# Two-part signal for the softmax division, low-rank product first in the last MLP slice, and reordered masking and rounding at the boundary of four tiles

## What was changed

The large multiplication of the division signals by itself, and TensorE waits for the second only ahead of the two transposes that read it. In the last of the eight slices the low-rank product is issued ahead of the two down halves and has a semaphore of its own, `s_ad`, for which `own_adapter` waits. At the boundary ScalarE's `high_z` moves ahead of `heads_t`, and VectorE's `own_adapter` and `rest_z` move ahead of `add_attention`, while `next_query` goes behind `rest_x`.

```diff
-        s_out = sem("s_out")
+        s_out, s_ad = sem("s_out"), sem("s_ad")
...
                         act.wait_ge(s_u, NF * M + NF)
                         high_x(t, 0, SQ - 1)
+                        high_z(M, 2)
                         heads_t(k)
                         if S < NSUP - 1:
                             keys_t(k + 1)
                         act.wait_ge(s_x3, k + 1)
                         high_x(k, SQ - 1, 1)
-                        high_z(M, 2)
...
-                v.tensor_tensor(pe[:, :, 0:P], pe[:, :, 0:P], inv.broadcast_to([P, 2 * QB, P]), ALU.mult)
+                v.tensor_tensor(pe[:, :, 0:P], pe[:, :, 0:P], inv.broadcast_to([P, 2 * QB, P]), ALU.mult).then_inc(s_pr, 1)
                 v.tensor_tensor(PR1[:]...).then_inc(s_pr, 1)
...
                 if j < 2:
                     dve.wait_ge(s_la, 2 * M + j + 1)
                 else:
-                    dve.wait_ge(s_dn, NF * M + NF)
+                    dve.wait_ge(s_ad, M + 1)
...
                     else:
+                        own_adapter(M, 2)
                         rest_x(t, 0, SQ - 1, 2 * S + 1)
+                        rest_z(M, 2)
+                        add_attention(k)
+                        rest_x(k, SQ - 1, 1, 2 * S + 2)
                         next_query(k + 2)
-                        add_attention(k)
-                        own_adapter(M, 2)
-                        rest_x(k, SQ - 1, 1, 2 * S + 2)
-                        rest_z(M, 2)
...
             def probs_t(k):
-                pe.wait_ge(s_pr, k + 1)
+                pe.wait_ge(s_pr, 2 * k + 1)
...
+                pe.wait_ge(s_pr, 2 * k + 2)
                 for gp in range(2):
                     m = tr(ring(k, 0)[...], PR1[:, gp, :, :]...)
                 m.then_inc(s_ptp, 1)
...
+                def adapter():
+                    return mm3(PS[:, 4, :], W_F + FCOLS * f + F_AD, HH[f % 2][:], HR[f % 2][:], f == 0, f == NF - 1)
+
+                if f == NF - 1:
+                    adapter().then_inc(s_ad, 1)
                 for h in range(2):
-                    mm3(PS[:, 2 + h, :], W_F + FCOLS * f + F_D + P * h, HH[f % 2][:], HR[f % 2][:], f == 0, False)
-                mm3(PS[:, 4, :], W_F + FCOLS * f + F_AD, HH[f % 2][:], HR[f % 2][:], f == 0, f == NF - 1).then_inc(s_dn, 1)
+                    m = mm3(PS[:, 2 + h, :], W_F + FCOLS * f + F_D + P * h, HH[f % 2][:], HR[f % 2][:], f == 0, False)
+                if f < NF - 1:
+                    m = adapter()
+                m.then_inc(s_dn, 1)
```

## What the kernel has to compute

```python
scores = einsum(qg, k_all) * SCALE                 # 128-key window
p = softmax(where(allowed, scores, -inf))
x = x + einsum(einsum(p, v_all), Wo)

def lora(x, W, A, B):                              # A, B picked by subject
    return x @ W + (x @ A[subject]) @ B[subject]
h = silu(lora(x, Wg, Ag, Bg)) * lora(x, Wu, Au, Bu)
x = x + lora(h, Wd, Ad, Bd)
```

## Baseline

| | before |
|---|---|
| median of 3 runs | 438.49 us (437.58 to 443.17) |
| the profiled execution, its own time | 437.34 us |
| its span | 435.2 us |
| TensorE matmul busy | 394.2 us (91%) |
| VectorE busy | 248.2 us (57%) |
| ScalarE busy | 197.4 us (45%) |
| TensorE's share of the chain of waits | 70% |
| VectorE's share of it | 13% |

### Profiler output for the unedited kernel

How to read it: one execution, slowest core, us unless ns; L and a number is a source line. 1 busy time by engine, 2 the same in 40 slices (tenths; PEclk the granted TensorE clock), 3 DMA queues, 4 the chain that set the end, 5 groups by cost and what they waited for, 6 DMA issues and landing times.

```text
span 435.2 us, 9095 instructions
## 1 busy us (share of the span) xinstructions
PE 394.2 (91%) x3601; PEld 310.8 (71%) x3601; DVE 248.2 (57%) x540; ACT 197.4 (45%) x578; POOL 170.4 (39%) x165
## 2 busy tenths in 40 slices
PE   5799987789889999988999999899999996999994
PEld 4477766566567877777887878678878775788872
DVE  5458789489658656656644635585354343433332
ACT  1245457656636454464526454565364462222121
POOL 4777205776675586557543355451000000000000
PEclk9689999899999999999999999999999998899999
DMA  5738586222211221232221202021000000100001
GB/s 150 227 105 276 187 272 176 58 68 72 74 40 55 81 56 52 59 88 67 81 63 42 62 25 68 22 90 47 17 0 2 2 2 0 50 1 2 0 0 48
DMA packets 21622, 30.28 MB, mean 70 GB/s; under 512 B 8084, under 2 KB 16860, under 8 KB 21580
## 3 DMA queue, kind: packets, MB, share of 16 engines
q1 hardware_dynamic: 13664, 15.91, 11.9%
q0 software_dynamic: 7456, 12.97, 10.5%
q10 hardware_dynamic: 460, 0.83, 0.5%
HBM read 31.29 MB, written 4.85 MB: 83 GB/s over the span
## 4 chain that ended last, share of the span: by engine, by line
PE 70%; DVE 13%; issue 6%; DMA 5%; ACT 3%; POOL 2%; DVEq 0%; SPq 0%; POOLq 0%
PE PS L1378 16%; PE PS L1379 15%; PE PS L1380 15%; PE PS L1171 8%; PE PS L1371 3%; DVE PEXP L989 3%; PE PS L1318 3%; PE PS L1227 3%; PE PS L1362 2%; PE PS L1214 2%; PE PS L1364 1%; DMA k_new<-KVN 1%; DMA WSEL<-in_layers,SIDX 1%; PE PS L1179 1%; DMA WRAW<-in_wmlp 1%
## 5 line engine op out<-in xcount | busy, mean ns | idle before, releaser
L422 POOL DMA_INDIRECT KV<-k_new,NIDX x64 | 70.9, 1107 | 72.8 <-DMA KV<-in_kvpool,OIDX 31.9
L414 POOL DMA_INDIRECT KV<-in_kvpool,OIDX x64 | 65.5, 1023 | 39.0 <-PE PS L1364 20.7
L1378 PE MATMUL PS<-XH,WH 128*128 128x512 f32 x144 | 59.7, 415 | 1.9 <-DVE GA L1027 0.7
L1027 DVE SCALAR_TENSOR_TENSOR GA<-TH,PS 128x512 f32<-128x512 f32 x32 | 22.0, 687 | 64.1 <-ACT TH L586 64.1
L1380 PE MATMUL PS<-XH,WR 128*128 128x512 f32 x144 | 56.8, 394 | 0.0
L1379 PE MATMUL PS<-XR,WH 128*128 128x512 f32 x144 | 56.7, 394 | 0.0
L550 ACT ACTIVATE PEXP<-PS,NMX 128x160 f32<-128x160 f32 x128 | 48.7, 402 | 13.3 <-DVE NMX L978 13.3
L586 ACT ACTIVATE TH<-PS 128x512 f32<-128x512 f32 x32 | 19.2, 598 | 60.6 <-PE PS L1380 60.6
L592 ACT ACTIVATE HH<-HF 128x512 fp32r<-128x512 f32 x32 | 20.2, 632 | 56.4 <-DVE HF L1034 56.4
L1378 PE MATMUL PS<-HH,WH 128*128 128x512 f32 x96 | 39.1, 408 | 3.7 <-DVE HR L1040 3.7
L1379 PE MATMUL PS<-HR,WH 128*128 128x512 f32 x96 | 37.7, 392 | 0.0
(11 more groups left out here) (197 smaller groups left out, 796.7 us busy)
## 6 DMA issues: line engine op xcount, KB each, us to landing
WRAW<-in_wmlp SPq DMA_DIRECT2D x6, 576.0 KB, 5.6
MASK<-keys_seen SPq DMA_DIRECT2D x64, 40.0 KB
X<-in_x SPq DMA_DIRECT2D x4, 512.0 KB, 4.8
k_new<-KVN SPq DMA_DIRECT2D x8, 256.0 KB, 3.0
out<-QT SPq DMA_DIRECT2D x8, 256.0 KB, 2.3
KV<-k_new,NIDX POOLq DMA_INDIRECT x80, 2.7
KV<-in_kvpool,OIDX POOLq DMA_INDIRECT x64, 2.9
WRAW<-in_wmlp SPq DMA_DIRECT2D x1, 832.0 KB, 6.1
```

The costliest lines, as they stand in the source:

```text
L414: g.indirect_dma_start(KV0[k % SQ][:, j, :], None, kvpool, bass.IndirectOffsetOnAxis(OIDX[:, QB * k + j:QB * k + j + 1], 0)).then_inc(s_ol ...
L422: g.indirect_dma_start(KV0[k % SQ][:, j, :], None, knew, bass.IndirectOffsetOnAxis(NIDX[:, QB * k + j:QB * k + j + 1], 0), bounds_check=NT ...
L1027: v.scalar_tensor_tensor(GA[:], TH[:], 1.0, PS[:, 0, :], ALU.add, ALU.mult).then_inc(s_ga, 1)
L1378: mm(o, wh, high, start=start, stop=False)
```

## On the chip

The edit saved 2.8% of the run time.

| | after |
|---|---|
| median of 4 runs | 426.27 us (424.73 to 429.54) |
| ratio to the kernel before (438.82 us with one more run than above) | 0.9724, 95% interval 0.9674 to 0.9773 |
| the profiled execution, its own time | 426.35 us |
| its span | 424.2 us |

The kernel became 2.8% faster.

The account below looks back on a forecast made before the run. TensorE was taken to set the time between 130 and 430 us. Division 4.3, last boundary 5.1, end 1.4 and first two boundaries 0.3 sum to 11.1 us, from 438.5 to 427.4 us, range 425.0 to 431.0.

Parts of the forecast that it names:

- the four terms: Savings on TensorE: division 4.3 us, last boundary 5.1, end 1.4, first two boundaries 0.3; sum 11.1 us.
- The last boundary: After tile 15's projection: next phase starts at 366.40 instead of 370.23, 3.8 us; with 1.3 for the clock, 5.1 us.
- The clock there: Last boundary: if without the pause the clock stays up, the next phase's first six matmuls save 1.3 us more.
- The end: Wait of 2.17 us before 428.10: six matmuls move under it, so 1.37 us goes.
- The division: Twelve waits of TensorE's transposes for the small multiplication, 0.49 us each: about 0.36 off each, 4.3 us.
- The first two boundaries: Scores already hide most of the chain and the moved query rotation pushes the maxima back: only 0.3 us for both.
- The way to a slower kernel: Postponed rotation delays maxima 0.85 us at two boundaries, reaching TensorE in full; other waits reappear: 440.2 us; slower, chance 0.01.
- The worse case: Clock falls at the last boundary all the same and half of the division's waits come back: 431.5 us.

## Looking back

### Why the prediction was right

The forecast was 427.4 us against a measured median of 426.27 (ratio to the kernel before 0.9724, interval 0.9674 to 0.9773). The two traces differ by 11.0 us where 11.1 had been summed. The main cause, as foreseen, is the last of the three boundaries, 5.1 of the 11.0 us: the masking and rounding of the low-rank product no longer stand behind the attention's addition in VectorE's and ScalarE's lists, so TensorE's wait of 2.50 us and the half-speed matmuls behind it are gone. Of the four terms two were right to 0.1 us, one was 0.7 us too high and one 1.0 us too low. That the sum came so close is partly luck: as measured the terms make 11.4 us, and the profiled execution of the changed kernel came to its first division 0.4 us later (88.28 against 87.87 us), which no edit explains.

- **The last boundary, forecast 5.1 us: right.** From the division of tile 15 to the gate product of the next phase's MLP TensorE took 19.27 us before and 13.87 after; 0.33 of the difference is the division, 5.07 the boundary. The forecast's two parts hold as well: the next phase's first matmul comes 3.79 us earlier (forecast 3.8), and from it to the gate product it takes 1.28 us less (forecast 1.3). 2.7 of the 5.07 us is the pause of 2.50 us for ZR, the remainder of the low-rank product, with what surrounds it; 2.3 is the stretch behind it: matmuls that had run at half speed, 2.6 us, less 0.3 us that the changed kernel waits there for another remainder. With the old order of ScalarE's and VectorE's lists alone put back, the pause returned at exactly 2.50 us and the kernel lost 5.3 us. The reordering works because VectorE works in order: the mask had stood behind an addition for which VectorE waited 4.06 us, though its own operand was ready for the last 2.7 us of them.
- **The clock there, forecast to stay up if the pause went: right.** With the order of the kernel before left as it was and the pause filled with ten matmuls whose result nobody reads, the wait for ZR stayed and the half speed went: from the low-rank matmuls behind the pause to the gate product 5.03 us instead of 7.64. But this part of the gain is not the same in each execution: with the old lists put back only eight matmuls were slow, where the kernel before had thirteen.
- **The end, forecast 1.37 us: right.** The last wait for ZR went from 2.17 to 0.79 us. With the low-rank product behind the two down halves again it was 2.2 us, and the kernel lost 1.4 us there and only 0.2 elsewhere.
- **The division, forecast 4.3 us: too high by 0.7.** The step that failed counted 12 waits at 0.36 us. Each is worth 0.33 (18.77 us from one tile to the next with one signal for the division, 18.44 with two), and eleven of the twelve count: the ten of the four-tile phases, 3.3 us, and the first of the two in the prologue, where the time from the first division (87.87 us before, 88.28 after) to the second fell from 6.62 to 6.29 us, as ScalarE's copy of the transposed probabilities, behind which the second division comes, starts 2.41 us after the first division instead of 2.74. The second division, before and then after:

```profile
94.49 1.23 DVE L989 TENSOR_TENSOR PEXP<-PEXP,RINV 128x1024 f32<-128x1024 f32 x1
```

```profile
94.57 1.22 DVE L989 TENSOR_TENSOR PEXP<-PEXP,RINV 128x1024 f32<-128x1024 f32 x1
```

  The second in the prologue is worth nothing: it moved on to the next wait, that for VectorE's copy of the transposed probabilities, which grew there from 1.09 to 1.43 us.
- **The first two boundaries, forecast 0.3 us: too low by 1.0.** The step that failed said that the query rotation, moved back, delays the maxima on VectorE and takes back most of what the shorter chain gains; TensorE's wait for ZR there was 0.57 us at each. The maxima do come later, by 0.95 us at the second boundary, but the delay fits into slack in front of VectorE's next mask, which needs a product of TensorE in any case: the mask starts 15.23 us after the division before it, and 15.22 with the rotation moved forward again. Each boundary gained 0.64 us, and the interval around it with the rotation forward was the same to 0.01 us (16.11 and 16.06 us against 16.10 and 16.06). The way to a slower kernel that had been named, by that same delay, did not come about.

The worse case named in the forecast, 431.5 us, does not follow from its own terms: 427.4 with 1.3 for the clock and half of 4.3 for the division is 430.9.

### What to carry to other kernels

When an engine waits in order for one operand while the work behind that wait already has its own, move that work forward: here it was worth 5.1 us at one place where TensorE had nothing else to do, and 0.64 where scores hid most of it. Price such a move by the first wait after it that stays: a result that is needed only after another engine's later result may come later at no cost as long as it still comes first; here 0.95 us fitted, with nothing to spare. A wait taken away in front of a later wait of the same chain moves there. Count a pause of the tensor engine with the slow matmuls behind it, but count those as a chance and not as a sum.

### What was unexpected of the hardware

**The clock after a short pause is not fixed by the program.** Behind the pause of 2.50 us, in the kernel before, the granted clock (third figure from the end) was this:

```profile
367.50:370.20 2.70, 2.69 (x6) 2.17 (x7) 0.00 (x0) 0.00 (x0) 0.00 (x0) 0.50 0.00 0
```

That is the lower of the two levels (1.2 GHz); the matmuls started 0.43 us apart instead of 0.23. Thirteen were slow in this execution and eight with the old lists of ScalarE and VectorE put back, behind the same pause. Behind a wait of 2.17 us at the end it fell in one execution (the kernel with the filled pause, 0.52 over the closing stretch) and stayed at 1.00 in two others (the kernel before, and that with the low-rank product last). Each of the seven executions has three waits of 1.18 or 1.19 us for HR, the remainder of a slice's hidden columns; behind 20 of these 21 the matmuls stayed fast, and behind one, in the run with one signal for the division, the clock fell (0.55 over the nine matmuls). Runs without a trace point the same way: of the 19 runs of the kernel before beside the experiments, four took 435.3 to 435.7 us at a mean granted clock of 0.982 or 0.983, where its profiled execution took 437.34 at 0.976. That is about what it would take without the slow matmuls (an estimate, 437.3 less 2.6), but no trace shows that they were absent. The Trainium skill, "TensorE: Matmul & The Clock Gate", section "What's actually happening", has the same of a kernel's start: the count of matmuls at the lower clock varies from run to run, "the same kernel measures 6, 11, or 14 cold-MMs". The counts here, 13, 8 and 9, are in line with that, though they come from three different kernels and from pauses within them, not from the start.

**The prologue varies as well.** Up to tile 4 it took 135.85 to 140.91 us over the seven profiled executions, and 4.6 of these 5.1 us lie ahead of the first division (87.87 to 92.52 us), where no edit acts. The stretch from 20 to 50 us in the kernel before, then with the old lists put back (start and end, length in us, busy us of PE, PEld, DVE, ACT and POOL with their instructions, granted clock, DMA share, GB/s):

```profile
20.00:50.00 30.00, 30.00 (x331) 22.36 (x331) 20.67 (x74) 14.45 (x36) 20.91 (x21) 0.92 0.57 187
```

```profile
20.00:50.00 30.00, 30.00 (x320) 21.65 (x317) 20.00 (x72) 13.70 (x34) 20.44 (x21) 0.84 0.56 187
```

TensorE was busy for all of it in both, at a granted clock of 0.92 and of 0.84. The three executions with the longest prologues are the three that show 0.84 there. Why it was lower in them stays open.
